# Contexts computed turned, with the values as weights, and GELU as one function, in a two-layer cross-attention kernel

### What does this kernel compute?

```python
# 64 sequences of 64 positions, width 256, all float32
def attention(q, k, v, mask):                       # layer 0: self ("S"), then cross ("C"); 16 heads of 16
    scores = einsum('bhqd,bhkd->bhqk', q, k) / sqrt(HD)
    scores = scores * mask - 10000.0 * (1.0 - mask)
    probs = softmax(scores, axis=-1)
    return einsum('bhqk,bhkd->bhqd', probs, v)

# layer 0
q, k, v = split(layernorm(x, ln1_s, ln1_b) @ w_qkv + b_qkv, 3)
x = x + merge(attention(q, k, v, ltor_mask)) @ w_ao + b_ao
q = layernorm(x, ln2_s, ln2_b) @ w_q + b_q
k, v = split(encoder @ w_kv + b_kv, 2)
x = x + merge(attention(q, k, v, cross_mask)) @ w_co + b_co
x = x + gelu(layernorm(x, ln3_s, ln3_b) @ w1 + b1) @ w2 + b2      # tanh form of GELU, 1024 hidden
# layer 1 ("G"): 32 query heads of 8 share 8 key and value heads
q, k, v = x @ Wq + bq, encoder @ Wk + bk, encoder @ Wv + bv
out = einsum('bkgls,bksd->bkgld', softmax(scores + mask), v)
x = layernorm(out @ Wo + bo + x) * gamma + beta
```

### What was edited?

In PO the values are now the weights, in tiles of 32 columns (two heads of 16, or the four blocks of G), and the turned probabilities are the moving side, 64 columns at a time; the context comes out already turned, four column groups of 32 side by side, and CT is gone. The sums of the exponentials come from further multiplications, by a matrix of ones. ACT makes the reciprocal as exp(-ln(sum)), DVE multiplies into `cT`. V is made as full 128x128 weight tiles with 256 (or 64) moving columns and is copied out in four pieces instead of two. GELU is one ACT function; H and GE on DVE and GE on ACT are gone. ACT's function tables are loaded by hand ahead of the first Exp or Ln after a GELU. `Wo` is loaded in another order of rows by four transfers. All step orders are written anew.

```diff
-    if kind in ("ET", "LN", "XT", "CT"):
+    if kind in ("ET", "LN", "XT"):
         return [("turn", "act")]
...
-        vb = [{a: sb(f"vb{s}{a}", NB, VPAIRS[a], PAIRW[a]) for a in "SCG"} for s in both]
-        attn = [sb(f"attn{s}", SUB, D) for s in both]
+        vb = [{a: sb(f"vb{s}{a}", NB, VWIDTH[a]) for a in "SCG"} for s in both]
+        ones_of = {a: sb(f"ones_{a}", 1 if a == "S" else 2, 32) for a in "SG"}
+        ones_of["C"] = ones_of["S"]
+        rec = [sb(f"rec{s}", SUB, D) for s in both]
...
             act.wait_ge(s_const, 1)
+            nc.scalar.preload_act_table_set("natural_log_exp_and_others")
             nc.scalar.activation(first_exp[:], ones1[:, 0:1], ACT.Exp)
...
+            layer = False
             for step, tile in ACTS:
                 kind, s = step[:2]
-                if kind in ("ET", "XT", "CT"):
-                    dst = {"ET": eT, "XT": zT, "CT": cT}[kind][s]
+                if kind in ("PT", "PO") and layer:
+                    nc.scalar.preload_act_table_set("natural_log_exp_and_others")
+                layer = kind == "H" or layer and kind not in ("PT", "PO")
+                if kind in ("ET", "XT"):
+                    dst = {"ET": eT, "XT": zT}[kind][s]
...
+                    src = bank(step, tile, "v")[:, 0:SUB * n * 2 * d].rearrange("p (t g h d) -> p t g h d", t=SUB, h=2, d=d)
                     for h in range(2):
-                        half = slice(SEQ * h, SEQ * h + SEQ)
-                        src = bank(step, tile, "v")[half, 0:NB * n * d].rearrange("p (b g d) -> p b g d", b=NB, d=d)
-                        last = nc.scalar.copy(vb[s][a][half, :, :, (d + 1) * h:(d + 1) * h + d], src)
+                        for q in range(BPS):
+                            last = nc.scalar.copy(values_of(s, a, h, q), src[SEQ * q:SEQ * q + SEQ, :, :, h, :])
...
+                elif kind == "PO":
+
+                    a, t = step[2:]
+                    wait(act, filled, s, step, tile, "o")
+                    if a != "S" or tile:
+                        wait(act, by_dve, s, ("PO", s, {"S": "G", "C": "S", "G": "C"}[a], t), tile - (a == "S"), "o")
+                    nc.scalar.activation(rec[s][:, t, :], bank(step, tile, "o")[:, D:2 * D],
+                                         ACT.Ln).then_inc(act_link[s].sem, 1)
+                    wait(act, act_link, s, step, tile)
+                    nc.scalar.activation(rec[s][:, t, :], rec[s][:, t, :], ACT.Exp,
+                                         scale=-1.0).then_inc(reciprocal[s].sem, 1)
                 elif kind == "H":
...
                     for k in range(2):
                         c, lo = 2 * m + k, m % 2 * 512 + k * TOK
-                        src = bank(step, tile, "h")[:, k * TOK:(k + 1) * TOK]
-                        nc.scalar.activation(su[s][:, m // 2, lo:lo + TOK], src, ACT.Identity, bias=col_1[:, c:c + 1])
-                        last = nc.scalar.activation(su[s][:, 4 + m // 2, lo:lo + TOK], src, ACT.Square,
-                                                    bias=col_1c[:, c:c + 1], scale=CUBIC)
+                        last = nc.scalar.activation(su[s][:, m // 2, lo:lo + TOK],
+                                                    bank(step, tile, "h")[:, k * TOK:(k + 1) * TOK],
+                                                    ACT.Gelu_apprx_tanh, bias=col_1[:, c:c + 1])
                     last.then_inc(by_act[s].sem, 1)
-                elif kind == "GE":
-                    m = step[2]
-                    part = su[s][:, 4 + m // 2, m % 2 * 512:m % 2 * 512 + 512]
-                    wait(act, argued, s, ("H", s, m), tile)
-                    nc.scalar.activation(part, part, ACT.Tanh, scale=0.7978845608028654).then_inc(tanhed[s].sem, 1)
...
                 elif kind == "PO":
-                    a, t = step[2:4]
...
-                    link(dve.reciprocal(inv, o[:, :, w - 1]))
...
-                    dve.tensor_tensor(ctx_rows, o, inv, ALU.mult).then_inc(by_dve[s].sem, 1)
+                    a, t = step[2:]
+                    wait(dve, reciprocal, s, step, tile)
...
+                    dve.tensor_tensor(cT[s][:, :, t * P:(t + 1) * P],
+                                      bank(step, tile, "o")[:, 0:D].rearrange("p (k n) -> p k n", k=KC),
+                                      rec[s][:, t, :].rearrange("p (k n) -> p k n", k=KC),
+                                      ALU.mult).then_inc(by_dve[s].sem, 1)
...
-                elif kind == "H":
...
-                    dve.scalar_tensor_tensor(out=sq, in0=sq, scalar=1.0, in1=hid, op0=ALU.add,
-                                             op1=ALU.mult).then_inc(argued[s].sem, 1)
-                elif kind == "GE":
...
-                    dve.scalar_tensor_tensor(out=hid, in0=th, scalar=1.0, in1=hid, op0=ALU.add,
-                                             op1=ALU.mult).then_inc(gelued[s].sem, 1)
...
-                elif kind == "CT":
-                    a = step[2]
-                    known = ready(by_dve, s, *last_of(by_dve, s, [(step, tile, "o") for step in context_steps(s, a)]))
-                    turn_rows(step, attn[s], claim(step, tile, "turn", known))
...
-                    for b in range(NB):
+                    for t in range(SUB):
                         for k in range(KC):
-                            for h in range(2):
-                                dst = o[SEQ * h:SEQ * h + SEQ, b * width:(b + 1) * width]
-                                last = nc.tensor.matmul(dst.rearrange("p (g d) -> p g d", d=d),
-                                                        src[:, k, b * SEQ:(b + 1) * SEQ], w[:, k, :, h, :],
-                                                        start=(k == 0), stop=(k == KC - 1))
+                            last = nc.tensor.matmul(o[:, t * width:(t + 1) * width], src[:, k, t * P:(t + 1) * P],
+                                                    w[:, k, :], start=(k == 0), stop=(k == KC - 1))
...
                 elif kind == "PO":
...
-                    for k in halves:
+                    first = SLOT[a, t, 0]
+                    if a == "G":
+                        turned = su[s][:, first:first + 2, :].rearrange("p k (i x n) -> p k i x n", i=4, x=2)
+                        for k in range(2):
+                            for q in range(BPS):
+                                for x in range(2):
+                                    for i in range(4):
+                                        at, lo = VAT[a][2 * (i % 2) + x], k * P + q * SEQ
+                                        nc.tensor.matmul(b[32 * i:32 * i + 32, lo:lo + SEQ],
+                                                         vb[s][a][:, t * BPS + q, at:at + 32],
+                                                         turned[:, k, i, x, q * SEQ:(q + 1) * SEQ],
+                                                         start=(x == 0), stop=(x == 1))
+                        for x in range(2):
+                            for i in range(4):
+                                last = nc.tensor.matmul(b[32 * i:32 * i + 32, D:2 * D].rearrange("p (k n) -> p k n", k=2),
+                                                        ones_of[a][:, x, :], turned[:, :, i, x, :],
+                                                        start=(x == 0), stop=(x == 1))
+                    else:
+                        turned = su[s][:, first, :].rearrange("p (i k n) -> p k i n", k=KC, i=4)
+                        for k in range(KC):
+                            for q in range(BPS):
+                                for i in range(4):
+                                    at, lo = VAT[a][4 * k + i], k * P + q * SEQ
+                                    nc.tensor.matmul(b[32 * i:32 * i + 32, lo:lo + SEQ],
+                                                     vb[s][a][:, t * BPS + q, at:at + 32],
+                                                     turned[:, k, i, q * SEQ:(q + 1) * SEQ], start=True, stop=True)
                         for i in range(4):
-                            for x in range(2):
-                                group, at = (2 * (i % 2) + x, 8 * k + 2 * i + x) if a == "G" else (4 * x + i, 4 * x + i)
-                                for q in range(BPS):
-                                    lo = (2 * i + x) * P + q * SEQ
-                                    last = nc.tensor.matmul(b[64 * q:64 * q + 64, at * w:(at + 1) * w],
-                                                            su[s][:, SLOT[a, t, k], lo:lo + SEQ],
-                                                            vb[s][a][:, t * BPS + q, group, :], start=True, stop=True)
+                            last = nc.tensor.matmul(b[32 * i:32 * i + 32, D:2 * D].rearrange("p (k n) -> p k n", k=KC),
+                                                    ones_of[a][:, 0, :], turned[:, :, i, :], start=True, stop=True)
...
-                    wait(pe, gelued, s, ("GE", s, m), tile)
+                    wait(pe, by_act, s, ("H", s, m), tile, "h")
```

(134 more changed lines are left out.)

77 lines of the change are left out of this document (14 added, 63 removed).

### What did one profiled run look like?

The page is one execution under the profiler, slowest core; times in us unless marked ns, Lnnn a source line. Parts: engine busy times, 40 slices in busy tenths (PEclk is TensorE's granted clock), DMA queues, the critical chain, the costliest instruction groups (busy, mean ns, idle before and its releaser), DMA issues.

```text
span 1033.0 us, 28554 instructions
## 1 busy us (share of the span) xinstructions
PE 962.6 (93%) x12382; PEld 830.9 (80%) x12382; DVE 732.9 (71%) x1064; ACT 596.8 (58%) x1266; POOL 390.4 (38%) x447
## 2 busy tenths in 40 slices
PE   6678999999999999999999999999999999997875
PEld 5556888889889898888889898888889888886754
DVE  4444776969588785959588785959588786958252
ACT  3355656656746656656747666657747556644241
POOL 1432344444414544343513545343513455233111
PEclk9888999999999999999999999999999999997785
DMA  9100000000001000100001000100001000000000
GB/s 261 44 2 1 20 13 24 15 12 5 1 4 48 27 13 1 37 23 18 1 2 38 22 18 2 38 22 17 1 2 37 22 18 2 15 2 11 2 11 11
DMA packets 30710, 22.27 MB, mean 22 GB/s; under 512 B 14455, under 2 KB 29818, under 8 KB 30586
## 3 DMA queue, kind: packets, MB, share of 16 engines
q1 hardware_dynamic: 27904, 20.43, 6.6%
q10 hardware_dynamic: 2682, 0.01, 0.2%
HBM read 16.24 MB, written 4.19 MB: 20 GB/s over the span
## 4 chain that ended last, share of the span: by engine, by line
PE 87%; DVE 4%; issue 3%; ACT 3%; POOL 1%; DMA 0%; POOLq 0%; ACTq 0%; DVEq 0%; SPq 0%
PE ring L865 26%; PE ring L987 12%; PE ring L971 11%; PE ring L1014 11%; PE ring L998 9%; PE ring L939 7%; PE scores L960 6%; PE ring L856 6%; DVE su L776 1%; DVE mx L775 1%; ACT su L549 1%; ACT cT L495 1%; DVE xr L804 1%; ACT zT L495 0%; DVE stats L750 0%
## 5 line engine op out<-in xcount | busy, mean ns | idle before, releaser
L549 ACT ACTIVATE su<-ring 128x512 f32<-128x512 f32 x256 | 138.4, 604 | 80.0 <-PE ring L971 78.6
L776 DVE TENSOR_TENSOR su<-su,mx 128x1024 f32<-128x1024 f32 x128 | 176.8, 1381 | 4.4
L775 DVE TENSOR_REDUCE mx<-su 128x16 f32<-128x1024 f32 x128 | 154.6, 1208 | 5.8 <-POOL su L651 5.8
L971 PE MATMUL ring<-ident,su 128*128 128x128 f32 x1024 | 140.0, 286 | 14.4 <-DVE su L776 14.4
L971 PEld LDWEIGHTS ring<-ident,su 128*128 128x128 f32 x1024 | 121.3, 146 | 29.0 <-DVE su L776 17.4
L651 POOL TENSOR_TENSOR su<-su,off_c 128x1024 f32<-128x1024 f32 x32 | 82.9, 2610 | 153.7 <-DVE su L766 153.7
L630 POOL TENSOR_SCALAR negm<-mv 128x2 f32<-128x2 f32 x64 | 15.1, 236 | 314.6 <-DVE mv L753 312.9
L865 PE MATMUL ring<-zT,w 128*128 128x256 f32 x512 | 119.7, 388 | 2.3 <-issue 1.2
L1014 PE MATMUL ring<-w,su 128*128 128x256 f32 x512 | 116.5, 381 | 0.0
L865 PEld LDWEIGHTS ring<-zT,w 128*128 128x128 f32 x512 | 97.3, 194 | 16.7 <-issue 1.4
L1014 PEld LDWEIGHTS ring<-w,su 128*128 128x128 f32 x512 | 96.1, 190 | 14.2 <-DVE su L820 1.6
(11 more groups left out here) (156 smaller groups left out, 1805.3 us busy)
## 6 DMA issues: line engine op xcount, KB each, us to landing
xin<-in_x SPq DMA_DIRECT2D x16, 256.0 KB, 3.6
ein<-in_ctx SPq DMA_DIRECT2D x16, 256.0 KB, 3.7
out<-res SPq DMA_DIRECT2D x16, 256.0 KB, 2.3
w<-in_L_xattn_w SPq DMA_DIRECT2D x2, 1024.0 KB, 7.1
mask_c<-in_mask_Bx1xSxS_ff SPq DMA_DIRECT2D x16, 64.0 KB, 2.3
mask_g<-in_mask_Bx1xSxS_ff SPq DMA_DIRECT2D x16, 64.0 KB, 2.3
w_qkv<-in_L_xattn_w_qkv SPq DMA_DIRECT2D x1, 768.0 KB, 6.0
w_kv<-in_L_xattn_w_kv SPq DMA_DIRECT2D x1, 512.0 KB, 7.2
```

Of the source, the lines that this page charges most:

```text
L549: nc.scalar.activation(su[s][:, SLOT[step[2:]], n * 512:(n + 1) * 512], bank(step, tile, f"p{n}")[:], ACT.Exp).then_inc(by_act[s].sem, 1)
L775: link(dve.tensor_reduce(top, v, AX.X, ALU.max))
L776: dve.tensor_tensor(v, v, top.unsqueeze(2).to_broadcast([P, 16, SEQ]), ALU.subtract).then_inc(shifted[s].sem, 1)
L971: last = nc.tensor.transpose(b[:, c * P:(c + 1) * P], su[s][:, SLOT[step[2:]], lo:lo + P], ident[:])
```

### How long did it take before?

| | |
|---|---|
| time, median of 3 runs | 1037.41 us |
| the profiled execution's own time | 1034.77 us |
| its span | 1033.0 us |
| PE busy | 962.6 us (93%) |
| DVE busy | 732.9 us (71%) |
| ACT busy | 596.8 us (58%) |
| POOL busy | 390.4 us (38%) |
| PE's share of the chain that ended last | 87% |

### What did the forecast say?

TensorE, busy 123.5 of 125 us in the middle turns, was taken as the bound. Savings of 2.2 us a tile, 35 us over 16 tiles, plus 6 us in the last stretch: 1037 - 35 - 6 = 996 us, between 974 and 1014.

### Faster or slower?

The kernel now needs 3.4% less time.

The changed kernel takes 1002.91 us, the median of four runs (1001.62 to 1005.21), against 1037.09 us before: a ratio of 0.9655, 95% interval 0.9621 to 0.9689, or 34 us less. The profiled execution took 1001.93 us, its span 1000.2 us.

What follows compares the result with a forecast made beforehand.

Steps and rivals of the forecast that it cites:

- TensorE bounds the turns, and relief of DVE and ACT buys little: Middle turns: TensorE busy 123.5 of 125 us, DVE 93, ACT 82, so removing DVE work buys little by itself.
- The transposes, 1.3 us a tile: Context transposes before the output projections: 0.44 us, three times a tile, go, saving 1.3 us a tile.
- PO stays as it was: Values times probabilities plus sums by ones: 1.15 + 0.86, 2.0 us a piece against 1.99 before, if four column groups overlap.
- The rival, an overlap only two wide: In PO, column groups overlap only two wide: a piece takes 3.7 us, the time ends near 1112 us; slower given 0.08.
- V saves 0.85 us a tile in its own pieces: Making V with full tiles: self and cross attention save 0.35 us in all, G's V 0.5 us of 1.05.
- The sum for the turns, 2.2 us a tile: TensorE's savings from transposes and V, with PO unchanged: 2.2 us a tile, 35 us over 16 tiles.
- GELU's lost hops give 6 us at the ends: Last stretch, where TensorE idles 31 of 153 us and waits count: GELU loses three hops; 6 us net put on it.
- Ln, Exp and the table loads take back some of it: Last stretch: Ln, Exp and table loads on ACT take back some of GELU's gain; the net is put at 6 us.
- ACT trades its work at about equal cost and has 43 us of slack a turn: ACT swaps Square, Tanh and copies for Ln and Exp at about equal cost, with 43 us of slack a turn.

### Why was the prediction right, and where its steps missed?

The forecast was 996 us in a range of 974 to 1014; the time is 1002.9 us, faster by 34 us where 41 were forecast. The main cause of the gain is TensorE's work taken out of turns that it fills, above all the transposes of the contexts. TensorE is busy 115.4 of 116.9 us in a turn before and 111.5 of 113.0 after, so the turn is 3.9 us shorter. With nothing but the transposes put back (four in front of each output projection), the turn went from 113.0 to 115.3 us, and the kernel took 1021.1 us: by its time 18 of the 34 us were lost again, and 16 by its ratio to the kernel before, which took 1040.8 us beside it. With V alone in its old form (64-column weight tiles) the turn was 114.3 us and the kernel took 1011.5: 9 us by the time, 6 by the ratio. So the two make 3.6 of the 3.9 us a turn, if they add up. The 0.3 us left was not isolated; PO's pieces, eight a turn, 1.83 to 1.99 us each before and 1.89 after for G, can hold it, and it leaves little to the new order of the steps in the middle turns. What the new order is worth at the start and the end was not tested.

- TensorE bounds the turns, and relief of DVE and ACT buys little: right. With GELU left out of the kernel before, which takes 10 us a turn off DVE and 10 off ACT, the time was 0.9988 of the whole one's, and the turn 116.87 us against 116.90.
- The transposes, 1.3 us a tile: nearly right. Put back, they cost 2.3 us a turn of two tiles, 1.1 us a tile.
- PO stays as it was, at 2.0 us for 64 records on values and 16 on ones, if the four column groups overlap: the mechanism was right and it came out slightly cheaper. G took 1.03 + 0.86 = 1.89 us; self and cross attention took 0.45 to 0.58 + 0.43 for half the records. The eight records of ones in 0.43 us are 54 ns each, a quarter of a projection's 216 ns. The Trainium skill, TensorE: Matmul & The Clock Gate, section Packing small matmuls, measures 2.38 times for three column tiles with 512 moving columns; four tiles that follow each other without a break gave 4.0 times here. The rival, an overlap only two wide with an end at 1112 us, did not come about.
- V saves 0.85 us a tile in its own pieces: this term was mis-sized. G's eight records of 64 moving columns took 0.84 us and not 0.5; they take the 105 to 109 ns of a transpose's record, which also has 128 columns of weights, and not that of 64 moving columns. The V of self and cross attention stands at 1.92 us in three of its four places in a turn, where it was 1.77 to 1.97 before; only behind another full-tile piece is it 1.73. So of V's own pieces only G's is clearly cheaper (1.06 before, 0.84 after), and the full tiles save besides at their neighbours: the piece behind a V of small tiles costs 0.15 to 0.2 us more than behind a full one. In sum, V's old form alone lengthened the turn by 1.3 us, 0.6 us a tile. The same skill page, section LDWEIGHTS, says that a weight load's time goes by its columns, whatever its rows; the 0.84 us agrees with a floor of that kind.
- The sum for the turns, 2.2 us a tile: 3.9 us a turn is 1.95 a tile. V and the transposes came out 0.4 us a tile short, and PO's small saving, put at nothing, made up a part. Over eight turns 1.95 us a tile is 31 us where the prediction had 35.
- GELU's lost hops give 6 us at the ends: this step failed. The span is 32.8 us shorter, of which eight turns at 3.9 us account for 31.3, so start and end together gave 1.5. They did not give it evenly. The start, up to the third of the sixteen tiles' hidden layers, went from 221.5 to 210.4 us; the last whole turn grew from 117.0 to 120.2 us, at full granted clock in both kernels, with TensorE idle 5.0 us where it was 1.3; the rest fell from 110.0 to 104.6 us, but the granted clock there was 0.85 where it was 0.73. How much of this is the clock, the new order of the steps or the hops was not separated. With the GELU left out altogether the kernel before took 1039.9 us against 1041.1, so in the old orders its hops were worth 1 us, at most 4 by the interval: they were not what the ends waited for. In the last stretch the chain goes by the scores' mask, maximum and subtraction and by the layer norms, which the change doesn't touch. A part of the last turn after the change shows it:

```profile
919.53 1.24 DVE su L778
...
920.90 2.37 POOL su L663
923.29 1.23 DVE mx L787
...
924.54 2.13 DVE su L788
```

- Ln, Exp and the table loads take back some of it: not for the loads. With Identity in GELU's place and without the loads the changed kernel took 1003.0 us. Ln and Exp stand on the chain just before the last output projection:

```profile
986.90 0.39 ACT rec L564
...
987.31 0.42 ACT rec L567
...
987.76 0.43 DVE cT L795
```

These 1.24 us stand where the kernel before had a reciprocal (0.37), a multiplication (0.43), four transposes (0.71) and a copy (0.59), 2.1 us; so they cost no more than what they replace. No run took them away without putting something slower in their place: with DVE's reciprocal instead, the kernel took 1141.8 us.

- ACT trades its work at about equal cost and has 43 us of slack a turn: right. It is busy 74.1 of 116.9 us in a turn before, so 42.8 idle, and 76.4 of 113.0 after, 5 of them for the table loads.

One thing that the prediction passed over would have mattered: how GELU's table switches fall in ACT's order. In the old orders the one function made the kernel 23 us slower, by 48 loads, some of them on TensorE's path. In the new orders there are 32, four in each turn, and leaving out all of them changed nothing. Whether it is the fewer switches or the loads placed by hand ahead of the wait (half of the 32) was not tried separately.

### What carries over to other kernels?

Where one engine fills the steady turns, add up only that engine's pieces, and price each by what stands in front of it: a full-tile matmul step behind small tiles costs more than behind its own kind. Relief of the other engines bought nothing there (10 us a turn off DVE and off ACT left the turn at 116.9 us), but idle time on them can take work over, as ACT took the reciprocals here. That idle time is only good for short steps on the way to the bounding engine: 21 us a turn of reciprocals on DVE, which had 38 us idle, made the turn 17 us longer. Where the turns are accounted for, look at the start and the end by themselves: here the last whole turn was 3 us slower than before while the middle ones were 4 us faster. Before one activation function replaces several from the table in use, count the switches that the order of the steps makes, and see which of them lie between a matmul and the one that waits for its result.

### What did the runs show of the hardware that was not expected?

- DVE's reciprocal of 128x256 took 1748 ns, the multiplication of the same size 425; in the kernel before, 16 elements took 248 ns and 32 took 354, so 6.2 to 6.6 ns an element. An addition of 128x512 took 691 ns, so the plain operations cost (691 - 425) / 256 = 1.0 ns an element. The Trainium skill, VectorE: DVE Perf Modes, section First, the fixed hardware budget, says that the operation is an iterated divide with a repeat count of 8; the six times as much per element measured here points the same way, without reaching eight. Ln and Exp on ACT made the same reciprocals in 387 + 417 ns.
- Each table load took 1283 ns in every kernel that had them, the figure of the Trainium skill's page ScalarE activation tables: per-element evaluation and per-set limits (section What a function is on this engine), and the next function began 0.01 us behind it.
- Small tiles beside each other, with weights of 128 rows and 32 columns in four column groups, ran at 16 ns a record (64 records in 1.03 us).
- Full-tile matmuls and transposes cost 0.15 to 0.2 us more behind small tiles than behind full ones (1.92 against 1.73 us for eight records, 0.59 against 0.44 us for four transposes).
